# Twelve shared-expert steps split eight before and four after the expert tiles, with a re-ordered routing of the last batch

### What does this kernel compute?

```python
h = _layernorm(x) * (1 + ca) + sa
x = x + ga * attention(h, Wq, Wk, Wv, Wo)          # rope, causal softmax
h = _layernorm(x) * (1 + cb) + sb                  # 1024 rows
shared = (silu(h @ Sg.T) * (h @ Su.T)) @ Sd.T * sigmoid(h @ sgate_w.T)
p = softmax(h @ gate_w.T)                          # 16 experts
topk_w, topk_ids = top_k(p, 4)
sparse = sum over e of (silu(h @ Wg[e].T) * (h @ Wu[e].T)) @ W2[e].T * coef[e]
x = x + gb * (shared + sparse)
```

### What was edited?

Steps 8 to 11 of the shared expert run behind the last tiles, and their gate/up weights stay in SBUF (`sgu_rest`) under the experts' weights; their down weights are read a second time (`sdn_late`). What the first eight steps have summed is scaled by the sigmoid on ScalarE and stored in the third of the three sums (`shared_in`). The last batch is routed ahead of the products in VectorE's and TensorE's order, its counts come out of the same PSUM bank as its ranks, and its rows are scattered choice by choice. The tiles' down product is plain fp32 with two matmuls in place of six, and its weights go straight from DRAM to where they stay. Five pieces of gate/up weights have buffers of their own (`staged`). ScalarE takes one eviction of a tile's transposed activations, VectorE the eviction of the output. At the end the sums are read in halves of two batches, and VectorE alone adds them.

```diff
-W_DN = 2 * 2 * HID
+W_DN = 2 * HID
+STAGED = 5
+LATE = 4
...
-        IN_ATTENTION, IN_SHARED = 3, 8
+        IN_ATTENTION, IN_SHARED = 3, 2
...
-        IN_TILE = (0, 1, 2, 3, 5, 6, 7, 9, 10)
+        IN_TILE = (1, 3, 5, 6, 8, 10, 12)
...
+        EARLY = STEPS - LATE
...
+            def load_down(j):
+                first, end = DOWN_GROUPS[j]
+                sp.dma_start(w_all[0:HALF_INNER, first:end, W_GU:W_EXPERT].bitcast(F32),
+                             down_rows[first * INNER:end * INNER, :].rearrange("(e r k) n -> r e (k n)", k=2, r=HALF_INNER)).then_inc(down_in[j], 16)
...
             sp.wait_ge(table_ok, 1)
-            for i in range(2):
-                sp.wait_ge(rows_sent[i], 16 * TOP_K * TOKEN_TILES // 2)
+            sp.wait_ge(rows_sent[0], 16 * TOP_K * NT * 2)
+            sp.wait_ge(rows_sent[1], 16 * TOP_K * NT)
...
+                    if t < TOP_K:
+                        sp.wait_ge(last_rows_sent[t], 16 * NT)
...
             for s in range(SUMS):
                 sp.wait_ge(sum_in[s], 16 * ((TILES - s + SUMS - 1) // SUMS))
-            for b in (0, 3, 1, 2):
+            for half in range(2):
                 for s in range(SUMS):
-                    sp.dma_start(summed[:, s, b], sums_d[s][b * SEQ:(b + 1) * SEQ, :].rearrange("(t p) n -> p t n", p=P)).then_inc(summed_in[b], 16)
...
+                    sp.dma_start(summed[:, s, 2 * half:2 * half + 2],
+                                 sums_d[s][half * HALF:(half + 1) * HALF, :].rearrange("(b p t) n -> p b t n", p=P, t=NT)).then_inc(summed_in[half], 16)
...
             def expert_down(t, e):
-                pe.wait_ge(at_lo, t + 1)
+                pe.wait_ge(at_out, t + 1)
...
-                n = 0
                 for k in range(2):
-                    for as_, ws in PASSES:
-                        mm = nc.tensor.matmul(yt_ps[t % 2], aT[0:HALF_INNER, t % 2, as_, k, :], w_dn[0:HALF_INNER, e, ws, k, :].rearrange("p e n -> p (e n)"),
-                                              start=(n == 0), stop=(n == 5))
-                        n += 1
+                    mm = nc.tensor.matmul(yt_ps[t % 2], aT[0:HALF_INNER, t % 2, k, :], w_dn[0:HALF_INNER, e, k, :].rearrange("p e n -> p (e n)"),
+                                          start=(k == 0), stop=(k == 1))
...
             gate_or_up(3, 0)
+            router_logits(b)
+            rows_back(b, bank[3])
+            logit_transposes(b)
             gate_or_up(3, 1)
-            router_logits(b)
             down(2)
-            rows_back(b, bank[3])
+            pe.wait_ge(rexp_ok, BATCH)
+            ranks(b)
+            totals(b)
             gate_or_up(4, 0)
...
             gate_or_up(7, 0)
             gate_or_up(7, 1)
             down(6)
-            gate_or_up(8, 0)
-            totals()
-            gate_or_up(8, 1)
-            down(7)
-            gate_or_up(9, 0)
-            table_transposes()
-            gate_or_up(9, 1)
-            down(8)
-            gate_or_up(10, 0)
-            gate_or_up(10, 1)
-            down(9)
-            gate_or_up(11, 0)
-            down(10)
             x_transposes(0)
             x_transposes(1)
-            down(11)
+            down(7)
...
                     act_transposes(i)
                     if i > 0:
                         expert_down(i - 1, expert_of[i - 1])
+                gate_or_up(8, 0)
+                gate_or_up(8, 1)
                 expert_down(TILES - 1, expert_of[TILES - 1])
+                gate_or_up(9, 0)
+                gate_or_up(9, 1)
+                down(8)
+                gate_or_up(10, 0)
+                gate_or_up(10, 1)
+                down(9)
+                gate_or_up(11, 0)
+                down(10)
+                down(11)
...
+            def shared_out(b):
+
+                act.wait_ge(down_ok, STEPS // 2 if b < 2 else EARLY)
+                act.wait_ge(chosen_ok, BATCH)
+                for t in range(NT):
+                    i = nc.scalar.activation(shared_add[b][:, t, :], y2_ps[b][:, t, :], ACT.Copy, scale=sig[:, b, t:t + 1])
+                i.then_inc(fin_ok, 1)
...
+            def late_out(b):
+
+                n = LATE_BATCHES.index(b)
+                dve.wait_ge(down_ok, STEPS)
                 for t in range(NT):
-                    i = nc.vector.scalar_tensor_tensor(shared_add[:, b % 2, t, :], y2_ps[b][:, t, :], sig[:, b, t:t + 1], gb[:, b, :], ALU.mult, ALU.mult)
-                i.then_inc(fin_ok, 1)
+                    i = nc.vector.scalar_tensor_tensor(late_add[:, n, t, :], y2_ps[b][:, t, :], sig[:, b, t:t + 1], summed[:, 0, b, t, :], ALU.mult, ALU.add)
+                i.then_inc(late_step, 1)
...
+            for k in range(TOP_K):
+                for t in range(NT):
+                    scatter_last(t, k)
+            pool.wait_ge(sums_zero, 16 * SUMS)
+            for b in range(BATCH):
+                pool.wait_ge(fin_ok, b + 1)
+                nc.gpsimd.dma_start(sums_of(SHARED_IN_SUM, b), shared_add[b]).then_inc(shared_in[b], 16)
             for t in range(TILES):
                 add_rows(t)
-
-            b = BATCH - 1
-            pool.wait_ge(summed_in[b], 16 * SUMS)
-            for s in range(1, SUMS):
-                nc.gpsimd.tensor_tensor(summed[:, 0, b], summed[:, 0, b], summed[:, s, b], ALU.add).then_inc(pool_step, 1)
...
```

More of the change, by code:

```diff
@@ L181, in build @@
         with ExitStack() as scope:
+            at(scope, "below_staged", [P, BELOW_SHARED - STAGED * 1024], F32)
+            staged = at(scope, "staged", [P, STAGED, 1024], F32)
+        with ExitStack() as scope:
             summed = at(scope, "summed", [P, SUMS, BATCH, NT, HID], F32)
-        shared_add = out_of[:, :, :].rearrange("p (r t) n -> p r t n", r=2)
+        shared_add = [*(out_of[:, 2 * b:2 * b + 2, :] for b in range(2)), *(on_act[:, 0, i, :].rearrange("p (t n) -> p t n", t=NT) for i in range(2))]
+        sdn_late = raw[:, 0, :].rearrange("p (j n) -> p j n", j=LATE)
+        late_add = raw[:, 1, :].rearrange("p (b t n) -> p b t n", b=2, t=NT)
         w_gu = w_all[:, :, 0:W_GU].rearrange("p e (s c g n) -> p e s c g n", s=2, c=KC, g=2)
-        w_dn = w_all[:, :, W_GU:W_EXPERT].rearrange("p e (s k n) -> p e s k n", s=2, k=2)
+        w_dn = w_all[:, :, W_GU:W_EXPERT].bitcast(F32).rearrange("p e (k n) -> p e k n", k=2)
         prob = probs[:, :].rearrange("p (r n) -> p r n", r=2)
@@ L195, in build @@
         prod = [on_act[:, r, 1, :] for r in range(2)]
+        act_late = raw[:, 2:4, :].rearrange("p r (i n) -> p r i n", i=2)
+        silu_late = [act_late[:, r, 0, :] for r in range(2)]
+        prod_late = [act_late[:, r, 1, :] for r in range(2)]
         x_rows = nc.dram_tensor("x_rows", (BLOCKS * P, ROW), F32).ap()
@@ L241, in build @@
         rows_sent = [sem(f"rows_sent{i}") for i in range(2)]
+        last_rows_sent = [sem(f"last_rows_sent{k}") for k in range(TOP_K)]
+        shared_in = [sem(f"shared_in{b}") for b in range(BATCH)]
         count_ok, table_step, at_tile_ok, tableT_ok, table_ok, one_of_step = (sem(n) for n in (
@@ L281, in build @@
         PIECES = LAST_AT + len(EXPERT_PIECES) - IN_ATTENTION - IN_SHARED
-        IN_TILE = (0, 1, 2, 3, 5, 6, 7, 9, 10)
-        LOAD_AFTER = (1, 2, 2, 3) + tuple(t + 5 for t in IN_TILE[:-RAW])
+        OVER_STAGED, OVER_SHARED = EXPERTS_AT + 4, EXPERTS_AT + 6
+        DOWN_AFTER = 11
+        IN_TILE = (1, 3, 5, 6, 8, 10, 12)
         def expert_piece(i):
@@ L289, in parts_of @@
         def parts_of(i):
[L291 to L294, removed]
+            return [(w_gu[:, e, :, :, :, off:off + m], gu_piece(i)[:, c, :, :, col:col + m]) for e, off, c, col, m in gu_parts(*expert_piece(i))]
         def parts_in_unit(b, p, first_unit):
@@ L324, in piece_with @@
             for i in [*range(FIRST_AT, SHARED_AT), *range(EXPERTS_AT, PIECES)]:
-                kind, first, *n = expert_piece(i)
-                holds = [first, first + 1] if kind == "dn" else [part[0] for part in gu_parts(first, n[0])]
+                holds = [part[0] for part in gu_parts(*expert_piece(i))]
                 for x in holds:
@@ L329, in piece_with, with silu_at, prod_at, sgu_at @@
             return max(at[x] for x in range(e + 1))
-        BY_POOL = tuple(list(range(SHARED_AT, EXPERTS_AT)))
+        BY_POOL = tuple(range(SHARED_AT, SHARED_AT + 4))
+        def silu_at(s):
+            return silu[s % 2] if s < EARLY else silu_late[s % 2]
+        def prod_at(s):
+            return prod[s % 2] if s < EARLY else prod_late[s % 2]
+        def sgu_at(n):
+            return sgu_first[:, n] if n < SHARED_CHUNKS - LATE else sgu_rest[:, n - (SHARED_CHUNKS - LATE)]
+        def in_ring(i):
+            return i if i < EXPERTS_AT else i - STAGED
+        def is_staged(i):
+            return EXPERTS_AT <= i < EXPERTS_AT + STAGED
+        SHARED_IN_SUM = SUMS - 1
+        def sums_of(s, b):
+            return sums_d[s][b * SEQ:(b + 1) * SEQ, :].rearrange("(p t) n -> p t n", t=NT)
         def wait_split(engine, i):
@@ L354, in gu_piece, with wait_landed @@
```

(154 more changed lines are left out.)

219 lines of the change are left out of this document (109 added, 110 removed).

### What does the profiler show before the change?

The page is one execution under the profiler, slowest core; times in us unless marked ns, Lnnn a source line. Parts: engine busy times, 40 slices in busy tenths (PEclk is TensorE's granted clock), DMA queues, the critical chain, the costliest instruction groups (busy, mean ns, idle before and its releaser), DMA issues.

```text
span 457.1 us, 9101 instructions
## 1 busy us (share of the span) xinstructions
PE 407.4 (89%) x2545; PEld 362.8 (79%) x2545; DVE 293.3 (64%) x1041; ACT 268.7 (59%) x759; POOL 302.8 (66%) x247
## 2 busy tenths in 40 slices
PE   4798799999989998999999999999989999999500
PEld 3596688899979897989989888878879899999500
DVE  3577686456875768765776735669879566666226
ACT  3456657677768765677577751733776555665300
POOL 1485677848566659778798963655468677777713
PEclk9999999999999999999999999999999999999855
DMA  7592079999950001000001341365696778877584
GB/s 246 205 326 76 1 248 349 336 339 340 339 170 25 1 24 37 18 21 28 25 14 39 105 132 53 101 211 147 185 253 126 127 130 131 131 131 107 62 243 135
DMA packets 55448, 65.30 MB, mean 143 GB/s; under 512 B 3560, under 2 KB 48744, under 8 KB 55400
## 3 DMA queue, kind: packets, MB, share of 16 engines
q1 hardware_dynamic: 47096, 54.04, 38.9%
q0 software_dynamic: 8304, 10.69, 14.6%
HBM read 29.09 MB, written 35.62 MB: 142 GB/s over the span
## 4 chain that ended last, share of the span: by engine, by line
PE 54%; DVE 13%; ACT 9%; issue 8%; DMA 7%; POOL 5%; SPq 1%; POOLq 0%; ACTq 0%; DVEq 0%
PE bank L685 7%; PE bank L651 7%; PE bank L588 6%; PE bank L709 6%; PE bank L492 5%; DMA sums<-out_of,ids 5%; PE bank L662 5%; PE bank L557 3%; ACT probs L974 3%; PE bank L531 2%; PE bank L546 2%; PE bank L571 2%; ACT work L954 2%; ACT probs L972 2%; PE bank L697 2%
## 5 line engine op out<-in xcount | busy, mean ns | idle before, releaser
L1727 POOL DMA_INDIRECT sums<-out_of,ids x47 | 77.7, 1653 | 28.6 <-ACT out_of L1116 16.4
L1692 POOL TENSOR_TENSOR probs<-probs,rsum 128x768 f32<-128x768 f32 x32 | 47.1, 1471 | 43.2 <-DVE rsum L1254 43.1
L588 PE MATMUL bank<-wo,oT 128*128 128x256 f32 x256 | 60.8, 380 | 0.0
L685 PE MATMUL bank<-w_all,xT 128*128 x282 | 56.9, 337 | 1.8 <-DVE xT L1449 0.7
L1670 POOL TENSOR_TENSOR work<-work,sinT 128x512 f32<-128x512 f32 x32 | 43.0, 1344 | 13.3 <-DVE w_all L1220 5.3
L588 PEld LDWEIGHTS bank<-wo,oT 128*128 128x128 f32 x256 | 46.6, 190 | 5.5
L492 PE MATMUL bank<-hT,wq 128*128 128x256 f32 x360 | 49.9, 288 | 0.2 <-DVE work L1228 0.2
L685 PEld LDWEIGHTS bank<-w_all,xT 128*128 128x128 f32 x282 | 44.3, 188 | 4.1 <-issue 3.7
L492 PEld LDWEIGHTS bank<-hT,wq 128*128 128x128 f32 x360 | 45.2, 191 | 1.5 <-issue 0.7
L709 PE MATMUL bank<-w_all,aT 88*128 x282 | 45.2, 296 | 0.0
L1675 POOL TENSOR_TENSOR qT<-work 128x512 f32<-128x512 f32 x32 | 43.5, 1360 | 2.5
(11 more groups left out here) (199 smaller groups left out, 964.0 us busy)
## 6 DMA issues: line engine op xcount, KB each, us to landing
x_rows<-blank SPq DMA_DIRECT2D x4, 4968.0 KB, 36.8
x_of_tile<-x_rows SPq DMA_DIRECT2D x47, 138.0 KB, 2.6
raw<-gate_up_dram SPq DMA_DIRECT2D x10, 512.0 KB
sums<-blank SPq DMA_DIRECT2D x3, 1152.0 KB, 8.0
summed<-sums SPq DMA_DIRECT2D x12, 256.0 KB, 5.4
raw<-down_dram SPq DMA_DIRECT2D x8, 352.0 KB
raw<-wq_dram SPq DMA_DIRECT2D x4, 512.0 KB
wo<-wo_dram SPq DMA_DIRECT2D x4, 512.0 KB, 8.4
```

Of the source, the lines that this page charges most:

```text
L588: mm = nc.tensor.matmul(y_ps[:, t, :], oT[:, j, t * P:(t + 1) * P], wo[:, 2 * p + j, :], start=(p == 0 and j == 0 and t == 0), stop=(p == ...
L685: mm = nc.tensor.matmul(gu_ps[t % 2], xT[:, t % 2, xsel, kc, :], w_gu[:, e, ws, kc, :, :].rearrange("p e g n -> p (e g) n"), start=(k == 0 ...
L1692: nc.gpsimd.tensor_tensor(e, e, by, ALU.mult).then_inc(norm_ok, 1)
L1727: nc.gpsimd.indirect_dma_start(sums_d[t % SUMS][:, :], bass.IndirectOffsetOnAxis(ids[:, t % IDS:t % IDS + 1], 0), out_of[:, t % 4, :], Non ...
```

### How fast was the old version?

| | |
|---|---|
| time, median of 3 runs | 459.25 us (458.51 to 459.56) |
| the profiled execution: its own time, and its span | 458.9 us, 457.1 us |
| TensorE busy (matmuls) | 407.4 us (89%) |
| VectorE, ScalarE, GpSimd busy | 293.3, 268.7, 302.8 us |
| HBM read, written | 29.09, 35.62 MB |

### Faster or slower?

Faster: a run takes 1.4% less time than it did.

The changed kernel takes 453.55 us (median of 9 runs, 449.0 to 454.93), the kernel before, beside it, 458.51 us (455.87 to 460.87). The ratio is 0.986, 95% interval 0.9827 to 0.9893. That is 5.0 us less by the medians and some 6 us by the ratio, where 21 us were forecast. The profiled execution took 449.0 us with a span of 447.0 us; it is the quickest of the nine.

The account below looks back on a forecast made before the run. The prediction took TensorE to bound the kernel around the change. From 459.25 us it took 15 (front), 5.5 (loop) and 3 (first dozen tiles) and added 2.5 (end): 438 us, range 430 to 448.

Parts of the forecast that it names:

- the tiles' new down product: Tile loop on TensorE: two plain fp32 matmuls take 0.43 us instead of 0.72, so the tile could fall to 1.83 us.
- eight plain fp32 matmuls: Price basis for the tile loop's down product: eight of the same width take 1.73 us, so two take 0.43.
- The period that was forecast, 1.95 us: Tile loop: about 1.95 us a tile, with GpSimd's row additions, 1.87 us apart back to back, in the way.
- 5.5 us of gain: Tile loop: the gain from a period of about 1.95 us over some 33 steady tiles.
- Four shared steps behind the tiles: Front: 16.5 us of products leave the chain, 15 booked; end: 2.5 us more ahead of the last down product.
- the rest of the late work hidden: End: other late shared work hides behind the landing of the last sums and their reading.
- The routing chain: Front: shorter routing has to bring the last batch's last scatter from 310.62 to about 305 us.
- The first dozen tiles: Start of the tiles: they lose the down splits and several loads, a guess of 3 us less.
- The end's final additions: End: the final additions move to VectorE in larger pieces, taken as even.
- one landing of 3.73 us: Tile loop: one GpSimd row addition needs 3.73 us more to land.
- The forecast's case for 461 us: Routing stalls TensorE, first tiles wait for weights and sums, VectorE's end costs 8 us: about 461 us; slower given 0.04.

### Why the time fell by a quarter of what was forecast

**Main cause.** The forecast booked the tiles' new down product, two plain fp32 matmuls, at 0.43 us, and it takes 0.87. It replaced six fp32r matmuls that took 0.72 us. TensorE sets the pace of the tile loop, so the tile went from 2.12 to 2.27 us instead of falling. Three kernels show it. The kernel before with this one product changed takes 2.26 us a tile and 461.41 us against 458.15. The changed kernel with six fp32r matmuls again takes 2.11 us a tile and 450.68 us against 452.93; the intervals of these two times overlap, the periods are clear. The changed kernel with the product cut to four fp32r matmuls, 0.48 us and so near the price that the forecast had booked, takes 1.89 us a tile where nothing interrupts it, and 440.71 us against 456.58 for the kernel before. (All three leave the low parts out of the product. The first still makes them, and in the last two no split work comes back, so they measure TensorE's price alone.) The changed kernel itself takes 453.55 us against 458.51.

**The step that failed.** The forecast took the shared down product, "eight plain fp32 matmuls" in 1.73 us, and divided by eight: 0.22 us each. The code of that product has four matmul calls (`for t in range(4)`), and the trace shows eight records. In the trace of the kernel before, the twelve steps with four calls each have 96:

```profile
L662 PE MATMUL bank<-sdn,on_act x96: 376/379/481, 274.6 to 323.3; 128*128 128x256 f32 x80, 64*128 64x256 f32 x16
```

Each plain fp32 matmul leaves two records. One of 256 columns costs 1.73 / 4 = 0.43 us, and two 0.87, which the profile after shows directly. By the same reading an fp32r matmul of this width costs 0.72 / 6 = 0.12 us, so one fp32 matmul is worth 3.6 fp32r ones, and two against six is a loss. The Trainium skill, page "FP8 and Floating Point Precision", section "TensorE Precision Notes", says that true fp32 takes four passes through the array. The trace agrees: by those four passes 4 x 256 columns, taken as one in each cycle of 2.4 GHz, are an estimate of 0.427 us, and 0.433 was measured.

**The period that was forecast, 1.95 us, with GpSimd's row additions in TensorE's way.** It was 2.27. With six fp32r matmuls in the changed kernel it was 2.11 us, TensorE's sum, so moving the output's eviction to VectorE did not stretch the loop. With the four it was 1.89 us, again TensorE's sum (0.48 + 0.22 + 0.97 + 0.22). GpSimd, which needs 1.87, stood just behind and was never shown to be the limit of the loop. What stretched that loop was the landing of single additions, which made the mean 2.05 us. So even at about the booked price the loop would have gained less than was forecast: its last 34 additions took 69.6 us against 71.5 before, where 5.5 us of gain stood in the sum. Of the 5.5 us that this stretch lost in the changed kernel (71.5 to 77.0 us), 4.5 are the down product, the same 4.5 as in the kernel before with only that product changed, and 1.0 is the shared step ahead of the last tile's down product.

**Four shared steps behind the tiles, forecast as 16.5 us less at the front and 2.5 us more at the end, with the rest of the late work hidden.** The net was right. With all twelve steps put in front again the changed kernel took 14.5 us more (467.47 against 452.93 us); its trace has 16.9 us at the front, 1.0 of it back at the last tile and 2.4 at the end. The price at the end came from elsewhere than was said: the step ahead of the last down product cost 1.0 us and not 2.5, and the late work that was to be hidden cost 2.4. This one part is worth more than the whole change: without it the change is 9.3 us slower than before.

**The routing chain, forecast to bring the last scatter to about 305 us.** It came to 297.5, and TensorE was busy without a pause from 296 to 306 us, across the start of the tiles. The front got 15.6 us shorter, and 15 were booked. With all steps in front again, the way from the first shared product to the first tile took 64.1 us against 62.8 before, so the rest of the change costs about 1.3 us there.

**The first dozen tiles, a guess of 3 us less.** Wrong in sign: 6.9 us to the first row addition against 5.9, and from there to the 13th 32.2 against 30.9, together 2.3 us more. Two gaps stand out. ScalarE waits 2.3 us in front of one split for VectorE's part of the one before, and TensorE then stands still for 1.6 us. Soon after, VectorE waits for an addition that takes 7.9 us to land (8.1 in a second execution), and a later addition starts 3.4 us (5.1) behind the one before it. Spreading the splits over other tiles removed the first gap and cost more elsewhere (456.25 us against 456.58 before); a landing of 8.7 us stood in the chain of that kernel. In all three executions the slow addition is issued within 3 us of the start of a load of 1056 KB of down weights. That the load delays it was not tested, and what bounds this stage stays open.

**The end's final additions, forecast as even.** The end took 26.0 us from the last addition against 25.2. Without late steps the new end, with fewer and larger reads and VectorE alone, took 23.6, so it is 1.6 us quicker, and the late sums take 2.4 us back.

Over all: 15 us at the front came. In the loop 5.5 us of gain stood in the sum and 4.5 of loss came, together 10 of the 14 us by which the stages miss the forecast of 21. Of these about 7 are the price that was half of the true one (77.0 us against 69.6 with four fp32r matmuls); most of the rest are the gaps behind slow landings, where the forecast had reckoned with one landing of 3.73 us and no others. The start of the tiles, a guess with nothing behind it, is another 5. The last tile and the end cost 1.8 us together where 2.5 were booked, and the front gave 0.6 more. The forecast's case for 461 us, in which the routing stalls the front and the end costs 8 us, did not come: the two took about 1.3 and 0.8 us.

### What carries over to other kernels?

Before a matmul's price is taken from a row that says "xN", compare N with the number of calls in the code: here a plain fp32 matmul leaves two records and costs as much as 3.6 fp32r ones, so on TensorE a product in three fp32r passes is cheaper than the same product in plain fp32 (0.72 against 0.87 us). What the splits for these passes cost on ScalarE and VectorE no run here shows by itself. Where an engine has no idle time in a loop, a change of a tenth of a microsecond in its share shows up once per tile; where the first tiles are paced by loads and splits instead, it does not. Work of one engine is well placed where that engine would wait for transfers at the end of a kernel: of the 16.9 us that it took at the front, the end and the last tile took back 3.4. And a wait for work newer than its buffer needs (here the addition of tile t - 6, where a ring of eight needs that of tile t - 8) costs nothing while the loop is slow, and slow landings show through it as gaps once the loop is fast; whether a looser wait would close them was not run.

### What was not expected of the hardware?

Giving TensorE 0.38 us less per tile in the changed kernel (2.27 to 1.89) made the landing of the row additions visible. Most take 3.7 to 4.5 us to land, and now and then one takes 5 to 6, for a reason that no trace here shows. At 1.89 us a tile a landing of 5.65 us opened a gap (3.46 us between two additions), and so did two of 5.1 us (2.9 us); at 2.27 us a tile a landing of 5.0 us, before a wait of the same kind, stayed hidden. And the attention stage ended at 257.7 us in one execution of the changed kernel and at 261.5 in another, with a granted clock of 1.00 in one and 0.83 in the other between 20 and 40 us: a single profiled span can be off by 3.7 us, half of the 7.0 that the change gained in the stages behind.
